# Layer-norm roots applied behind the products, the projection sent transposed, bias rows spread by products of ones, and loads reordered

### Which function is being tuned?

```python
# block 1
h  = layernorm(x)
q, k, v = split(h @ w_qkv.T)                    # 16 heads of 16
k, v = concat(ctx[:, :256], k), concat(ctx[:, 256:], v)   # 487 keys
x  = x + tanh(g_xattn[0]) * (softmax(q k^T / 4) v @ w_proj.T + b_proj)
h  = layernorm(x)
g  = sigmoid(h @ gate_w.T)                      # 16 experts, top 4, weights summed to 1
x  = x + tanh(g_ffn[0]) * (shared(h) + sum_e combine_e * (silu(h Wi_e) * (h Vi_e)) Wo_e)
# block 2
h  = rmsnorm(layernorm(x)) @ W_in.T + b_in
x  = x + tanh(g_xattn[1]) * (h + depool(rmsnorm(ctx)[:, :256]))
x  = x + tanh(g_ffn[1]) * bitlinear(gelu(bitlinear(layernorm(x), W1, b1)), W2, b2)
# bitlinear: weights rounded to -1, 0, 1 times mean |W|; activations to 8 bits per token
```

### What does the change do?

Layer norm 1: the centred x is transposed and multiplied at once, and the root of the variance, spread by a product of ones with a diagonal, multiplies the products (keys, queries), or scales the eviction (values). The weights of the projection are centred on chip (ScalarE takes the sums, GpSimd subtracts), so that the projection comes out centred and transposed and is added to the transposed, centred x; the untransposed x is recovered by a transpose and a product that gives the mean. Expert blocks 0 and 1 and the gates work on the input without its root. The rows of biases are loaded once, not 112 times, and spread by products with ones. The loads are split and put in another order, and the sums, roundings and clips of w2 come at other places.

```diff
- WARM_H, WARM_W2) = (10, 3, 2, 2, 2, 1, 2, 2, 8, 2, 14, 1)
+ WARM_H, WARM_W2) = (7, 3, 2, 2, 2, 1, 2, 2, 6, 2, 14, 1)
 H_PIECES = ((0, 512), (512, 768), (768, H4))
 
 
 PIECES = 4
 PIECE = 2 * H4 // 2
-ROUND_AT = {3: (0,), 4: (1, 2), 5: (3,), 6: (4, 5), 7: (6,)}
-CLIP_AT = {5: (0,), 6: (1,), 7: (2,)}
...
+ABS_AT = {0: (0, 1), 5: (1, 0), 6: (1, 1)}
+ROUND_AT = {3: (0,), 4: (1, 2), 5: (3,), 8: (4, 5)}
+CLIP_AT = {5: (0,), 6: (1,)}
 
...
-        rows = sb("rows_sb", [128, R_N])
+        junk = sb("junk", [128, D], BF16)
+        rows = sb("rows_sb", [1, R_N])
...
-            sp.dma_start(keys[:, :, 0:S], kctx).then_inc(in_k, 16)
-            sp.dma_start(wv[:, :, :], wv_in).then_inc(in_wv, 16)
+            sp.dma_start(keys[:, 0, 0:S], kctx[:, 0, :]).then_inc(in_k[0], 16)
+            sp.dma_start(wqk[:, 1, :], wqk_in[1]).then_inc(in_qk[1], 16)
+            sp.dma_start(keys[:, 1, 0:S], kctx[:, 1, :]).then_inc(in_k[1], 16)
+            sp.dma_start(vraw[:, :, :], vctx).then_inc(in_v, 16)
             sp.dma_start(lens[0:T, :], lens_in.broadcast_to([T, S])).then_inc(in_lens, 16)
-            sp.dma_start(vraw[:, :, :], vctx).then_inc(in_v, 16)
             sp.dma_start(patches[0:T, :], patches_in).then_inc(in_pat, 16)
-            sp.dma_start(cst2[:, :], cst2_in).then_inc(in_cst2, 16)
+            sp.wait_ge(in_wv, 16)
             sp.wait_ge(s["wp_zero"], 1)
             for j in range(GH):
                 sp.dma_start(wproj[STRIP * j:STRIP * j + DH, :, :], wproj_in[j]).then_inc(in_proj, 16)
             sp.dma_start(wproj[DH:DH + 1, 0, :], bproj_in).then_inc(in_proj, 16)
+            sp.dma_start(cst2[:, :], cst2_in).then_inc(in_cst2, 16)
+            sp.dma_start(rows[:, :], rows_in).then_inc(in_rows, 16)
+
             def ups(b):
                 sp.dma_start(ffn[:, b, 0:UPS], ffn_in[b, :, 0:UPS]).then_inc(in_ffn[b], 16)
 
...
 
             sp.wait_ge(in_v, 16)
             ups(0)
-            sp.wait_ge(in_cst2, 16)
-            downs(0)
             sp.wait_ge(in_proj, 80)
             sp.dma_start(gate[:, :, :], gate_in).then_inc(in_gate, 16)
+            downs(0)
+            sp.wait_ge(in_rows, 16)
+            ups(1)
+            sp.wait_ge(in_ffn[0], 16)
+            downs(1)
+            sp.wait_ge(in_down[0], 16)
             sp.dma_start(win[:, :], win_in).then_inc(in_win, 16)
-            sp.wait_ge(in_ffn[0], 16)
-            sp.dma_start(rows[0:T, :], rows_in.broadcast_to([T, R_N])).then_inc(in_rows, 16)
-            sp.wait_ge(in_down[0], 16)
-            ups(1)
+            sp.wait_ge(in_ffn[1], 16)
+            ups(2)
+            sp.wait_ge(in_down[1], 16)
+            downs(2)
             sp.wait_ge(in_win, 16)
-            downs(1)
-            sp.wait_ge(in_rows, 16)
-            ups(2)
-            sp.wait_ge(in_ffn[1], 16)
-            downs(2)
-            sp.wait_ge(in_down[1], 16)
+            ups(3)
+            sp.wait_ge(in_ffn[2], 16)
+            downs(3)
+            sp.wait_ge(in_down[2], 16)
             sp.dma_start(w1[:, 0:H4], w1_in[:, 0:H4]).then_inc(in_w1[0], 16)
-            sp.wait_ge(in_ffn[2], 16)
+            sp.wait_ge(in_ffn[3], 16)
             sp.dma_start(w1[:, H4:], w1_in[:, H4:]).then_inc(in_w1[1], 16)
-            sp.wait_ge(in_down[2], 16)
+            sp.wait_ge(in_down[3], 16)
+            ups(4)
+            sp.wait_ge(in_w1[0], 16)
+            downs(4)
+            sp.wait_ge(in_w1[1], 16)
+            ups(5)
+            sp.wait_ge(in_ffn[4], 16)
+            downs(5)
+            sp.wait_ge(in_down[4], 16)
             sp.dma_start(w2[:, 0:H4], w2_in[:, 0:H4]).then_inc(in_w2[0], 16)
-            sp.wait_ge(in_w1[0], 16)
+            sp.wait_ge(in_ffn[5], 16)
+            ups(6)
+            sp.wait_ge(in_down[5], 16)
+            downs(6)
+            sp.wait_ge(in_w2[0], 16)
             sp.dma_start(w2[:, H4:], w2_in[:, H4:]).then_inc(in_w2[1], 16)
-            sp.wait_ge(in_w1[1], 16)
-            ups(3)
-            downs(3)
-            sp.wait_ge(in_w2[0], 16)
-            ups(4)
-            downs(4)
+            sp.wait_ge(in_ffn[6], 16)
+            ups(7)
+            sp.wait_ge(in_down[6], 16)
+            downs(7)
             sp.wait_ge(in_w2[1], 16)
-            for b in range(5, NB):
-                sp.wait_ge(in_ffn[b - 2], 16)
-                ups(b)
-                downs(b)
+            ups(8)
+            sp.wait_ge(in_ffn[7], 16)
+            downs(8)
...
+            def centred(group):
+
+                pool.wait_ge(s["wps_act"], group + 1)
+                g.tensor_scalar(wproj[:, group, :], wproj[:, group, :], proj_mean[:, group:group + 1], None, ALU.subtract)\
+                    .then_inc(s["wpc_pool"], 1)
+
+            for group in range(NG):
+                centred(group)
 
...
+            act.dma_start(wqk[:, 0, :], wqk_in[0]).then_inc(in_qk[0], 16)
+            act.dma_start(wv[:, :, :], wv_in).then_inc(in_wv, 16)
 
...
+            def b1_out(half):
+
+                act.wait_ge(s["b1_pe"], half + 1)
+                a.activation(hf[0:T, half * 512:(half + 1) * 512], bank((7, 2)[half])[0:T, :], ACT.Copy)\
+                    .then_inc(s["b1_act"], 1)
+
...
+            def proj_sums(g):
+
+                act.wait_ge(in_proj, 80)
+                a.activation(w1q[:, g * D:(g + 1) * D], wproj[:, g, :], ACT.Copy, scale=1.0 / D, accum_out=proj_mean[:, g:g + 1])\
+                    .then_inc(s["wps_act"], 1)
 
...
+            act.wait_ge(s["v_pe"], 1)
+            act.wait_ge(s["root"], 1)
+            act.wait_ge(s["vst_zero"], 2)
+            a.activation(vst[0:T, NCH, :, 0:DH], bank(7)[0:T, 0:D].rearrange("p (h d) -> p h d", d=DH), ACT.Copy,
+                         scale=rs[0:T, 0, 1:2]).then_inc(s["v_own"], 1)
             act.wait_ge(s["kq_pe"], 3)
+            a.activation(keys[:, 1, S:KEYS], bank(5)[:, 0:T], ACT.Copy).then_inc(s["kq_act"], 1)
+            act.wait_ge(s["kq_pe"], 4)
             query_out(1, 4)
             query_out(3, 4)
-            act.wait_ge(s["kq_dve"], 2)
-            query_out(2, 5)
-            act.wait_ge(s["v_pe"], 1)
-            act.wait_ge(s["vst_zero"], 2)
-            a.activation(vst[0:T, NCH, :, 0:DH], bank(7)[0:T, 0:D].rearrange("p (h d) -> p h d", d=DH), ACT.Copy)\
-                .then_inc(s["v_own"], 1)
             exp_heads(0, 1)
             exp_heads(0, 0)
-            act.wait_ge(in_pat, 16)
-            a.activation(junk[0:T, 0:DC], patches[0:T, :], ACT.Square, accum_out=psq[0:T, 0:1]).then_inc(s["sq_act"], 1)
+            proj_sums(0)
+            proj_sums(1)
...
+            act.wait_ge(s["wps_act"], NG)
+            act.wait_ge(s["sq_act"], 1)
+            weights_abs(0, 0)
             act.wait_ge(s["gt_pe"], 1)
-            a.activation(gth[0:T, :], bank(6)[0:T, 0:NE], ACT.Tanh, scale=0.5).then_inc(s["th_act"], 1)
-            for b in range(1, NB):
+            act.wait_ge(s["half_pool"], 1)
+            a.activation(gth[0:T, :], bank(6)[0:T, 0:NE], ACT.Tanh, scale=rs[0:T, 1, 3:4]).then_inc(s["th_act"], 1)
+            for b in range(NB):
                 silu_of(b)
-                if b <= 2:
-                    weights_abs(1, b - 1)
+                if b in ABS_AT:
+                    weights_abs(*ABS_AT[b])
                 for step in ROUND_AT.get(b, ()):
                     round_weights(step)
...
+            round_weights(6)
...
-                last = mm(bank(4)[0:T, 0:D], oT[:, g, :], wproj[:, g, :], start=g == 0, stop=g == NG - 1)
+
+                pe.wait_ge(s["wpc_pool"], g + 1)
+                for c in range(2):
+                    last = mm(bank(4 + c)[:, 0:T], wproj[:, g, c * 128:(c + 1) * 128], oT[:, g, :],
+                              start=g == 0, stop=g == NG - 1)
                 if g == NG - 1:
                     last.then_inc(s["pj_pe"], 1)
+
+            def b1_row(half):
+
+                pe.wait_ge(in_rows, 16)
+                at = R_B1 + half * 512
+                mm(bank((7, 2)[half])[0:T, :], ones[0:1, 0:T], rows[:, at:at + 512], start=True, stop=True)\
+                    .then_inc(s["b1_pe"], 1)
 
...
+            heads_of(0, 0, 5, xr).then_inc(s["kq_pe"], 1)
+            roots_of(1, 3)
+            heads_of(0, 1, 6, xr).then_inc(s["kq_pe"], 1)
+            own_v()
             pe.wait_ge(s["pads"], 2)
-            pe.wait_ge(in_qk[0], 16)
-            heads_of(0, 0, 5)
-            heads_of(0, 1, 5).then_inc(s["kq_pe"], 1)
-            pe.wait_ge(in_qk[1], 16)
-            heads_of(1, 0, 6).then_inc(s["kq_pe"], 1)
-            pe.wait_ge(in_k, 16)
+            pe.wait_ge(in_k[0], 16)
             pe.wait_ge(s["kq_dve"], 2)
             scores(0)
             scores(1)
-            heads_of(1, 1, 4).then_inc(s["kq_pe"], 1)
-            own_v()
+            pe.wait_ge(in_qk[1], 16)
+            pe.wait_ge(s["xT_out"], 2)
+            heads_of(1, 0, 5, xT).then_inc(s["kq_pe"], 1)
+            heads_of(1, 1, 4, xT).then_inc(s["kq_pe"], 1)
+            pe.wait_ge(in_k[1], 16)
             pe.wait_ge(s["kq_act"], 2)
...
```

(161 more changed lines are left out.)

148 lines of the change are left out of this document (54 added, 94 removed).

### What does the profiler show before the change?

How to read it: one execution, slowest core, us unless ns; L and a number is a source line. 1 busy time by engine, 2 the same in 40 slices (tenths; PEclk the granted TensorE clock), 3 DMA queues, 4 the chain that set the end, 5 groups by cost and what they waited for, 6 DMA issues and landing times.

```text
span 80.1 us, 1928 instructions; the slowest of 8 cores (79.3 to 80.1 us)
## 1 busy us (share of the span) xinstructions
PE 68.4 (85%) x613; PEld 49.7 (62%) x613; DVE 49.3 (62%) x124; ACT 36.9 (46%) x68; POOL 18.5 (23%) x43
## 2 busy tenths in 40 slices
PE   0988399998999999668899999999999989699650
PEld 0325353286788867326799999899999535253430
DVE  3232228977692174473678798836896667599750
ACT  0700016038628851798026337746694821614720
POOL 5039578200207934614000000000000003300000
PEclk9999999999999999999999999999999999999999
DMA  0999996889989989998999897999000000000002
GB/s 0 233 124 272 270 256 144 211 242 119 195 236 321 223 197 197 223 321 237 158 274 294 240 338 277 284 255 340 18 4 0 0 0 8 0 0 0 0 0 57
DMA packets 5371, 13.15 MB, mean 164 GB/s; under 512 B 769, under 2 KB 1618, under 8 KB 5362
## 3 DMA queue, kind: packets, MB, share of 16 engines
q1 hardware_dynamic: 4930, 12.44, 59.4%
q10 hardware_dynamic: 432, 0.60, 3.1%
HBM read 12.92 MB, written 0.11 MB: 163 GB/s over the span
## 4 chain that ended last, share of the span: by engine, by line
PE 64%; DVE 13%; DMA 10%; issue 7%; ACT 1%; ACTq 1%; DVEq 1%
PE banks L712 19%; PE banks L723 10%; DMA wqk_sb<-wqk 10%; PE banks L561 6%; PE banks L546 6%; PE banks L570 5%; PE banks L588 2%; PE banks L577 2%; PE banks L529 2%; PE banks L581 2%; DVE nm L827 1%; PE banks L553 1%; PE banks L784 1%; PE banks L764 1%; ACT h L502 1%
## 5 line engine op out<-in xcount | busy, mean ns | idle before, releaser
L588 PE MATMUL banks<-onesb 128*128 128x512 bf16 x51 | 14.6, 414 | 2.0 <-POOL keys L305 1.9
L712 PE MATMUL banks<-xT,ffn_sb 128*128 128x112 f32 x128 | 15.7, 276 | 0.0
L712 PEld LDWEIGHTS banks<-xT,ffn_sb 128*128 128x128 f32 x128 | 15.3, 192 | 0.3
L827 DVE TENSOR_REDUCE nm<-banks 112x2 f32<-112x974 f32 x8 | 9.3, 1170 | 3.2 <-PE banks L546 3.1
L403 ACT ACTIVATE probsT<-banks 125x896 f32<-125x896 f32 x8 | 7.1, 916 | 7.0 <-PE banks L561 7.0
L588 PEld LDWEIGHTS banks<-onesb 128*128 128x128 bf16 x51 | 5.2, 105 | 7.7 <-issue 4.7
L723 PE MATMUL banks<-ffn_sb,hT 128*112 128x256 f32 x36 | 9.4, 383 | 0.2 <-issue 0.2
L936 DVE SCALAR_TENSOR_TENSOR xs<-banks,gsg,xs 112x256 f32<-112x256 f32 x16 | 7.7, 481 | 1.0 <-DVE gsg L962 0.2
L378 POOL TENSOR_TENSOR rs<-rsum,cst_sb 112x1 f32<-112x1 f32 x1 | 0.6, 606 | 29.3 <-DVE u L1019 29.3
L546 PE MATMUL banks<-keys,queries 32*112 32x487 f32 x32 | 7.3, 606 | 0.0
L561 PE MATMUL banks<-shifted,turned_keys 32*125 32x112 f32 x128 | 7.2, 276 | 0.0
(11 more groups left out here) (170 smaller groups left out, 101.9 us busy)
## 6 DMA issues: line engine op xcount, KB each, us to landing
ffn_sb<-ffn SPq DMA_DIRECT2D x9, 512.0 KB, 5.8
ffn_sb<-ffn SPq DMA_DIRECT2D x9, 256.0 KB, 5.6
w_sb<-w SPq DMA_DIRECT2D x4, 512.0 KB, 6.3
rows_sb<-rows SPq DMA_DIRECT2D x1, 784.0 KB, 6.9
wqk_sb<-wqk ACTq DMA_DIRECT2D x2, 256.0 KB, 5.2
vraw<-vctx SPq DMA_DIRECT2D x1, 384.0 KB, 10.0
keys<-kctx SPq DMA_DIRECT2D x1, 375.0 KB, 7.8
win_sb<-win SPq DMA_DIRECT2D x1, 257.0 KB, 5.6
```

Of the source, the lines that this page charges most:

```text
L588: mm(bank(to), onesb[:, 0:128], onesb[:, :], start=True, stop=True)
L712: last = mm(bank(b % 3)[:, i * T:(i + 1) * T], ffn[:, b, at:at + HID], from_[:, k * T:(k + 1) * T], start=k == 0, stop=k == 1)
L827: v.tensor_reduce(nm[0:T, g, 2 * h:2 * h + 2, row], PS[0:T, 2 * h:2 * h + 2, 0:KEYS], AX.X, ALU.max, negate=True).then_inc(s["max_dve"], 1)
```

### How fast was the old version?

| | |
|---|---|
| median, three runs | 81.97 us |
| profiled execution's own time | 81.66 us |
| its span (slowest core; all 79.3 to 80.1) | 80.1 us |
| TensorE busy, clock granted | 68.4 us (85%), 0.995 to 1.000 |
| VectorE busy | 49.3 us (62%) |
| ScalarE busy | 36.9 us (46%) |
| GpSimd busy | 18.5 us (23%) |
| loaded from HBM | 12.92 MB |
| the second pair of query and key weights lands | at 9.62 us |
| first norm: VectorE's wait for the root | 1.22 us |
| two transposes; products for the gates; roots spread | 0.40; 0.54; 0.24 us |
| two products with one column | 0.34 us |
| ScalarE, a quarter of w1 or w2: scaled; rounded | 1.23; 1.15 us |

### What did the forecast say?

TensorE was taken to bound the middle, a weight load the start. Terms -1.0 + 0.6 - 1.7 + 1.3 + 1.9 + 0.2 = +1.3, cut to +0.7 on 81.97, gave 82.7 us, range 80.2 to 84.3.

### Did it help?

The edit cost 7.6% of the run time.

The changed kernel took 88.12 us (median of four runs, 87.81 to 89.39) against 81.80 us before (81.52 to 82.86): 6.3 us slower. The ratio is 1.076, with a 95% interval of 1.072 to 1.080; it is taken over the fast runs alone, those within 1.5% of a kernel's fastest in which neither die lags at a lower clock. The forecast was 82.7 us, 80.2 to 84.3.

What follows compares the result with a forecast made beforehand.

Steps and rivals of the forecast that it cites:

- head start of the attention: Before the first scores: sending the unnormalised, centred input at once starts them about 1.0 us earlier, if value weights land in time.
- the attention: Ahead of the last projection product: a bias row and the centring product fill 1.12 us idle and exceed it by 0.6.
- bias rows inside the expert loop: In the expert loop: three spread rows of 256 columns cost 1.3 us, since TensorE has no gaps there.
- discount of 0.6 us: On the whole sum: +1.3 was taken as +0.7, as part of the second stall should hide behind gaps priced as full.
- second norm: From the last projection product to the second expert block: 6.28 us shrinks to 4.6, saving 1.7.
- tail: After the last silu: late rounding of half of w2 delays the xT copy 1.9 us; roundings and clip before gelu add 0.2.
- second stall: A stall the prediction does not place further; part of it should hide behind gaps priced as full, hence +0.7.

Runs made afterwards that it cites:

- the kernel with the old order of loads: Changed kernel with rows loaded, w2 early, fillers of before, values late, and loads from the first expert block on in the earlier kernel's order: 85.26 us.

### Why was the prediction wrong?

The direction was right, the size was not: +0.7 us was forecast and +6.3 measured, outside the range. Three terms of the sum failed. The head start of the attention (-1.0 us) measured +0.2; the attention (+0.6) measured +1.9; the bias rows inside the expert loop (+1.3) measured +2.6. A discount of 0.6 us had nothing behind it, and the slowest core's fall to half the clock, 1.4 us, stood at nothing. The second norm and the tail came as forecast. The stages are those of one core at the full clock, 85.2 us, held against one of 80.1 before.

**Main cause.** Every core at full clock takes 84.7 us instead of about 80, and this comes from two parts of the change. Spreading the bias rows by products with ones costs 2.4 us: with the rows loaded 112-fold again, such cores took 82.3 us. Moving the loads, sums and roundings of w2 to the end costs 1.6 us: with them back alone, 83.1. With both back they took 80.1 us, as before the change. The remaining 1.4 of the 6.3 us is the slowest core's: in three of four runs it is one with a lower granted clock, 0.975 to 0.98, and the one such core in a trace spends over 3 us at half of TensorE's clock, which in the profiled run before the change no core does. With rows and w2 both put back the kernel still took 88.60 us, as only 13 of 32 cores kept the full clock, in a session in which the kernel before took 84.61 with 58 of 64. So the two parts are the cause of what every full-clock core lost, and undoing them does not bring the kernel's time back. With the fillers of before as well and the value products behind the scores again it came down to 85.3 us, with 84.6 for the kernel before beside it.

**The head start** (1.0 us was counted for sending the unnormalised input first, if the value weights land in time). They did not. They landed at 9.4 us, the value products took 1.09 us ahead of the scores, which the sum left out, and the scores started 0.2 us later than before. With the value products moved behind the keys and queries of the second pair of heads, the scores started at 8.6 to 9.2 us on undisturbed cores, against 9.5 to 10.4 before the change, and full-clock cores took 83.7 instead of 84.7 us, so the expected microsecond was there and was spent on that order.

**The attention** (+0.6 was counted, for a bias row and a centring product put into 1.12 us of idle TensorE ahead of the last projection product). It was +1.9. From the first projection product to the end of the last it took 4.69 us instead of 3.54, +1.15. The gap was there, but misread: 1.12 us is the idle time of the weight loads (PEld), and the line of the matmul in the kernel before has 0.73:

```profile
33.20 0.66 PE L581 MATMUL banks<-wproj_sb,oT 128*112 128x256 f32 x2 [0.73 <-DVE oT L877]
```

And the 512-column row product took 1.04 us, not the 0.86 that was scaled from 128-row expert products. With both put right the working gives 1.04 + 0.88 - 0.73 = 1.19. The other 0.7 us is in waits that the sum did not look at. The value products, now ahead of the scores, no longer cover ScalarE's copy of the queries near 13 us: TensorE waits 0.70 us for it, 0.29 more in that stretch, net of the products that left it. The 0.69 us wait for ScalarE's copy of sums near 28 us is new, and its stretch grew by 0.38. Moving ScalarE's squares did not remove it.

**The second norm** (-1.7 was counted). It measured -1.71: 4.57 us instead of 6.28 between the last projection product and the ups of block 1. That it fits to 0.01 is luck in part: the bias row took 1.04 us, not 0.86, the gates 0.31, not 0.54, and the errors cancelled.

**Rows inside the expert loop** (+1.3 was counted for three products of 0.43). The loop grew by 2.6 us. Each row product took 0.61 us (1.83), the column sums behind two of them took 0.54 instead of 0.34 (0.40), and the down products of block 3 waited 0.12 and then took 1.09 instead of 0.87 (0.34). The mechanism was right, the term was sized at half: products of one row were priced by their columns from products of 128 rows, and what they slow behind them was put at nothing. With the rows loaded, full-clock cores got back 2.4 us, less than all row products took, as VectorE then holds up the down products of block 3 by 0.9 us.

**The tail** (+1.9 and +0.2 were counted). The rounding of half of w2 behind the last silu holds up ScalarE's copy of xT: that wait was +1.4, the late last adds +0.4, the end +0.3: 2.1 in sum, as forecast. But the parts were then cut from 1.3 to 0.7 because "part of the second stall should hide". Nothing hid. The stages measured sum to +5.1 on the core compared, against +1.3.

**The clock.** Nothing was counted for it, and with eight cores one that falls to half the clock sets the time. That such stretches follow gaps on TensorE is seen in the traces: behind the waits of 0.78 and 1.35 us for the last adds and for xT at 67 to 70 us, behind a 2.55 us wait for expert weights at 43 to 45 us in the kernel with the old order of loads, behind standstills near 30 us where the rows are loaded. Not each gap brings a fall: the waits at 67 to 70 us are on all eight cores, and one fell. With rows, w2 and fillers (the products of ones that keep TensorE busy) undone (and two squares moved on ScalarE, which had changed nothing on the full-clock cores), putting the value products behind the keys and queries of the second pair took the share of full-clock cores from 29 of 64 to 26 of 32 and the time from 88.1 to 85.3 us, in one session. That shows their order as one source. It stays open what else makes them: with rows, w2, fillers, values and the later loads all undone the kernel still took 85.3 us beside 82.3 for the one before, while its full-clock cores took 79.4, less than before. Why TensorE stands still for up to 4 us near 30 us in the experiments with the rows loaded, with no wait that the profile shows, was not found; a packet of the instruction queue that comes late on those cores is a lead that no run tested.

### What carries over to other kernels?

On an engine that never waits, a product that replaces a load has to be paid for, and at its own shape's price: a one-row product of 256 columns took 0.61 us, where 0.43 was counted, and the column sums right behind it took 0.54 instead of 0.34. Read a gap of TensorE from the matmul's own line, not from that of its weight load. Before loads are put in a new order, follow the last of them to its use: w2 came later so that expert weights could come earlier, and its rounding then met the table load and the last copies on ScalarE. For a kernel timed by its slowest core, look at the granted clock of every core, and judge parts by the full-clock cores and the whole by the slowest.

### What was not expected of the hardware?

- A float32 product of one row with 256 columns took 0.61 us and with 512 columns 1.04 us, where two products of 128 rows with 256 columns took 0.87 together.
- TensorE ran at half speed at the start (four products 1.17 us, later 0.67) while the granted clock in the records was 1.000. With seven fillers three of the changed kernel's eight cores had such a start, with ten none.
- With the bias rows loaded, full-clock cores took 2.4 us less, yet the kernel took 88.51 us (88.12 with the whole change, in another session), since just 11 of 40 cores then kept the clock.
- The same 1.35 us wait stood on all eight cores of one execution, and TensorE's clock fell to half behind it on one.
